# GpSimd instead of VectorE floors the rounding steps of four weight groups

**Profiler page.** The page is one execution under the profiler, slowest core; times in us unless marked ns, Lnnn a source line. Parts: engine busy times, 40 slices in busy tenths (PEclk is TensorE's granted clock), DMA queues, the critical chain, the costliest instruction groups (busy, mean ns, idle before and its releaser), DMA issues.

```text
span 151.2 us, 2933 instructions; the slowest of 8 cores (147.3 to 151.2 us)
## 1 busy us (share of the span) xinstructions
PE 131.1 (87%) x934; PEld 75.0 (50%) x934; DVE 123.5 (82%) x247; ACT 99.2 (66%) x252; POOL 69.5 (46%) x88
## 2 busy tenths in 40 slices
PE   5994759997978986799967997999999998979991
PEld 5872535675553332343322333543665665647781
DVE  1538937989999999979999989697769999998911
ACT  0515556594989999878999899699752632552310
POOL 7996588009205359797932082042405433131200
PEclk9999965999999999559999999599999999999999
DMA  5952876799999741650011111100021000000111
GB/s 90 233 192 69 156 178 150 146 269 195 280 202 267 144 123 38 150 143 0 2 28 32 37 35 32 44 2 0 4 47 52 2 0 0 4 27 0 35 35 52
DMA packets 14069, 13.21 MB, mean 87 GB/s; under 512 B 2776, under 2 KB 12436, under 8 KB 14055
## 3 DMA queue, kind: packets, MB, share of 16 engines
q1 hardware_dynamic: 13105, 12.14, 33.6%
q10 hardware_dynamic: 950, 0.90, 3.0%
HBM read 9.72 MB, written 3.31 MB: 86 GB/s over the span
## 4 chain that ended last, share of the span: by engine, by line
PE 49%; DVE 21%; ACT 18%; issue 9%; POOL 0%; DVEq 0%; ACTq 0%; POOLq 0%
ACT probs L875 13%; PE ps L1143 11%; PE ps L1170 11%; PE ps L1129 10%; PE ps L1201 5%; DVE neg_max L1308 4%; PE ps L1011 3%; PE ps L968 3%; DVE steps_home L1253 3%; DVE scaled_home L1249 2%; DVE temp_home L457 2%; PE ps L1183 2%; PE ps L1047 1%; DVE a_normed L1227 1%; DVE temp_home L1351 1%
## 5 line engine op out<-in xcount | busy, mean ns | idle before, releaser
L875 ACT ACTIVATE probs<-ps,neg_max 128x549 f32<-128x549 f32 x73 | 51.9, 721 | 10.4 <-DVE neg_max L1308 9.5
L1308 DVE TENSOR_REDUCE neg_max<-ps 128x1 f32<-128x549 f32 x73 | 49.8, 717 | 7.2 <-PE ps L1129 7.0
L1129 PE MATMUL ps<-v_stack,k_stack 128*128 128x275 bf16 (+3 forms) x132 | 24.2, 303 | 6.8 <-ACT probs L875 6.3
L1143 PE MATMUL ps<-probs,q_scaled 128*32 128x275 f32 (+6 forms) x340 | 26.3, 407 | 0.8 <-ACT kvq L776 0.4
L1170 PE MATMUL ps<-w_gate_up_t,x_home 128*128 128x352 f32 (+2 forms) x80 | 24.1, 480 | 1.3 <-ACT x_home L776 1.3
L1129 PEld LDWEIGHTS ps<-v_stack,k_stack 128*128 128x128 bf16 (+1 forms) x132 | 8.4, 103 | 24.5 <-ACT probs L875 19.0
L1170 PEld LDWEIGHTS ps<-w_gate_up_t,x_home 128*128 128x128 f32 (+2 forms) x80 | 12.6, 179 | 9.3 <-ACT x_home L776 2.2
L1143 PEld LDWEIGHTS ps<-probs,q_scaled 128*32 128x32 f32 (+1 forms) x340 | 9.0, 112 | 13.2 <-issue 9.8
L875 ACT ACTIVATION_READ_ACCUMULATOR probs<-ps,neg_max 128x1 f32 x73 | 15.0, 205 | 0.0
L1201 PE MATMUL ps<-w_down_t,kvq_w_home 128*128 128x256 f32 (+5 forms) x72 | 12.6, 348 | 0.1
L1011 PE MATMUL ps<-kvq_w_home,a_normed_t 128*128 128x256 f32 x48 | 12.5, 397 | 0.0
(11 more groups left out here) (116 smaller groups left out, 214.0 us busy)
## 6 DMA issues: line engine op xcount, KB each, us to landing
w_raw<-w_rows_dram SPq DMA_DIRECT2D x4, 352.0 KB, 6.7
v_stack<-split_scratch SPq DMA_DIRECT2D x18, 68.6 KB, 3.8
k_stack<-split_scratch SPq DMA_DIRECT2D x18, 68.6 KB, 2.7
split_scratch<-kv_parts SPq DMA_DIRECT2D x3, 384.0 KB, 5.4
h_rows<-txt_dram SPq DMA_DIRECT2D x7, 128.0 KB, 4.7
kvq_w_home<-wkvq_dram ACTq DMA_DIRECT2D x3, 256.0 KB, 6.4
tok_w_home<-tok_wt_dram SPq DMA_DIRECT2D x2, 384.0 KB, 6.6
w_raw<-down_rows_dram SPq DMA_DIRECT2D x2, 352.0 KB, 7.4
```

Of the source, the lines that this page charges most:

```text
L875: act.activation(pt[:, g % PROBS, :], unit_scores(g), ACT.Exp, bias=negmax[:, qi % 2, n:n + 1], accum_out=zsum[:, qi % 2, n:n + 1]).then_i ...
L1129: mm = pe.matmul(bank(2 * slot + f, rows, o, o + s1 - s0, base), weights, columns, start=True, stop=True)
L1143: mm = pe.matmul(bank(b, 32, 0, s1 - s0, 32 * e), qs[lo:lo + k, s, c, j, :], pt[lo:lo + k, slot_of(qi, u), s0:s1], start=(c == 0), stop=(c ...
L1308: dve.tensor_reduce(negmax[:, qi % 2, n:n + 1], unit_scores(g), AX_X, ALU.max, negate=True)\
```

**Starting point.**

| | us |
|---|---|
| time, median of 3 runs (lowest to highest) | 153.97 (153.88 to 154.17) |
| profiled execution, its time | 152.98 |
| its span on the slowest core (all cores 147.3 to 151.2) | 151.2 |
| TensorE matmuls busy | 131.1 (87%) |
| VectorE busy | 123.5 (82%) |
| ScalarE busy | 99.2 (66%) |
| GpSimd busy | 69.5 (46%) |

**Computes.**

```python
h = tokens_of(x)                       # patches @ W + b, with cls and positions: 37 rows
h = concatenate([h, txt], axis=1)      # 549 rows of 256
h = h + attention(layernorm(h))        # 16 heads of 16, softmax over 549
h = h + ffn(layernorm(h))

def fp4_quant_dequant(x):              # blocks of 16 along the last axis
    scale = max(max(abs(xb)) / 6.0, 1e-12)
    xn = xb / scale
    idx = searchsorted(_MID, abs(xn))  # _MID  0.25 0.75 1.25 1.75 2.5 3.5 5.0
    return _GRID[idx] * sign(xn) * scale   # _GRID 0 0.5 1 1.5 2 3 4 6

def ffn(x):                            # the three weights are 704 x 256 or 256 x 704
    gate, y = fp4_linear(x, w_gate), fp4_linear(x, w_up)
    return fp4_linear(silu(gate) * y, w_down)   # fp4_linear quantises both operands
```

**Change tried.** The floor of groups 0, 2, 3 and 4 moves from VectorE's list to GpSimd's, directly ahead of the add on GpSimd. It is written as a minimum with 8 x FLAT, which is above every value that the steps take, and a maximum with FLAT, in one instruction. Groups 1 and 5, and the rows of the feed-forward part, stay as they are.

```diff
 turn_x.3>1 load_raw.1 take_q.1 turn_x.2>2
-w_floor.0 load_feed.4 middle.1 store_q.1 w_add.0 move_normed.2 move_normed.3
+load_feed.4 middle.1 store_q.1 w_floor_p.0 w_add.0 move_normed.2 move_normed.3
...
-w_abs.3 w_floor.2 score.26 w_scale.5 score.27 exp.25 w_add.2 max.26 move_sums.0.1 invert.1.0 score.28 exp.26
+w_abs.3 score.26 w_scale.5 score.27 exp.25 w_floor_p.2 w_add.2 max.26 move_sums.0.1 invert.1.0 score.28 exp.26
...
-score.31 max.30 load_q.3 move_w.0 w_quant.2 load_q.4 max.31 exp.30 w_scale.4 w_floor.3 exp.31 score.32 w_inverse.4
-score.33 w_add.3 move_q.2 invert.1.1 max.32
+score.31 max.30 load_q.3 move_w.0 w_quant.2 load_q.4 max.31 exp.30 w_scale.4 exp.31 score.32 w_inverse.4
+score.33 w_floor_p.3 w_add.3 move_q.2 invert.1.1 max.32
...
-max.38 weigh.1.1.0>6 exp.37 score.39 w_floor.4 exp.38 max.39 score.40 w_add.4 weigh.1.1.1 move_sums.1.0 max.40
+max.38 weigh.1.1.0>6 exp.37 score.39 exp.38 max.39 score.40 w_floor_p.4 w_add.4 weigh.1.1.1 move_sums.1.0 max.40
...
         def floored(stage, k):
-            return int((stage + "_floor", (k,)) in words)
+            return int((stage + "_floor", (k,)) in words or (stage + "_floor_p", (k,)) in words)
...
+            def floor(q):
+
+                pool.wait_ge(q.done, Q_STEPS)
+                pool.tensor_scalar(q.steps, q.steps, 8.0 * FLAT, FLAT, ALU.min, ALU.max).then_inc(q.done, 1)
+
...
-                 "w_norm": lambda r: w_norm(pool, r), "w_add": lambda r: add_steps(w_of(r)),
+                 "w_norm": lambda r: w_norm(pool, r), "w_floor_p": lambda r: floor(w_of(r)), "w_add": lambda r: add_steps(w_of(r)),
```

More of the change, by code:

```diff
@@ L69 @@
 load_temps.2 w_norm_d.0 proj_q.1>0 load_temps.4 take_v.1 a_norm.2 high.1 store_q.0 w_abs.0 rest.1 store_parts.0
-turn_x.3>1 load_raw.1 take_q.1 turn_x.2>2 w_floor.0 load_feed.4 middle.1 store_q.1 w_add.0 move_normed.2 move_normed.3
+turn_x.3>1 load_raw.1 take_q.1 turn_x.2>2 load_feed.4 middle.1 store_q.1 w_floor_p.0 w_add.0 move_normed.2 move_normed.3
 score.0 score.1 max.0 low.1 load_q.0 score.2 exp.0 max.1 w_take.0 store_parts.1 score.3 exp.1 max.2 load_temps.3
@@ L85 @@
 weigh.0.1.1 max.24 weigh.0.1.2 exp.23 w_max.5 load_feed.0 score.25 weigh.0.1.3 exp.24 max.25 load_feed.2 weigh.0.1.4
-w_abs.3 w_floor.2 score.26 w_scale.5 score.27 exp.25 w_add.2 max.26 move_sums.0.1 invert.1.0 score.28 exp.26
+w_abs.3 score.26 w_scale.5 score.27 exp.25 w_floor_p.2 w_add.2 max.26 move_sums.0.1 invert.1.0 score.28 exp.26
 max.27 turn_q.2>7 store_sums.0 max.28 scale_q.1.0 score.29 exp.27 w_take.2 max.29 exp.28 score.30 w_max.4 exp.29
-score.31 max.30 load_q.3 move_w.0 w_quant.2 load_q.4 max.31 exp.30 w_scale.4 w_floor.3 exp.31 score.32 w_inverse.4
-score.33 w_add.3 move_q.2 invert.1.1 max.32 score.34 load_v.3 turn_w.2>6 max.33 exp.32 scale_q.1.1 max.34 exp.33
+score.31 max.30 load_q.3 move_w.0 w_quant.2 load_q.4 max.31 exp.30 w_scale.4 exp.31 score.32 w_inverse.4
+score.33 w_floor_p.3 w_add.3 move_q.2 invert.1.1 max.32 score.34 load_v.3 turn_w.2>6 max.33 exp.32 scale_q.1.1 max.34 exp.33
 score.35 w_take.3 w_inverse.5 weigh.1.0.0>7 exp.34 max.35 move_w.2 load_k.3 weigh.1.0.1 exp.35 w_norm_d.4 weigh.1.0.2
 w_norm.5 w_abs.4 score.36 score.37 max.36 score.38 w_quant.3 weigh.1.0.3 load_attn.0 max.37 exp.36 weigh.1.0.4
-max.38 weigh.1.1.0>6 exp.37 score.39 w_floor.4 exp.38 max.39 score.40 w_add.4 weigh.1.1.1 move_sums.1.0 max.40
+max.38 weigh.1.1.0>6 exp.37 score.39 exp.38 max.39 score.40 w_floor_p.4 w_add.4 weigh.1.1.1 move_sums.1.0 max.40
 exp.39 score.41 weigh.1.1.2 max.41 exp.40 score.42 residual.0 weigh.1.1.3 exp.41 max.42 w_take.4 score.43 c_stats.0
```

**Forecast.** The prediction took VectorE and ScalarE both to limit the attention loop. It summed 153.97 - 0.45 (freed VectorE time) + 0.15 (GpSimd's charge) to about 153.7 us, with 152.9 to 154.8 us in 8 cases of 10.

**Effect.** Change in run time: +0.63%.

Over 20 executions beside 20 of the kernel before, the change had a median of 155.08 us against 153.95 us; the ratio is 1.0063, with a 95% interval of 1.0035 to 1.0091. It is slower by 0.5 to 1.4 us. A second series of 14 gave 155.00 against 153.79 us and 1.0065 [1.0027, 1.0104].

The account below looks back on a forecast made before the run.

Parts of the forecast that it names:

- GpSimd's pass costs 0.7 to 1.7 us: On GpSimd, each moved floor, a one-input pass on 128x704, was estimated at 0.7 to 1.7 us.
- GpSimd's list keeps up: At group 2's transpose, the tightest user, a slack of 1.3 us between GpSimd's product and TensorE's start should just hold.
- 0.3 to 1 us of each new pass pushes the list back: Ahead of GpSimd's adds, the part of each new pass not fitting into idle time delays GpSimd's list, some 0.3 to 1 us.
- The strongest way to slower that was named: GpSimd pass near 2.5 us, group 2's product late for TensorE: 0.3 to 0.8 us lost, 154.6 us; slower by over 0.2%: 0.31.
- VectorE's freed 1.55 us bring 0.4 to 0.5 us: In attention, three floors leaving VectorE free 1.55 us; about a quarter to a third reaches the end, 0.4 to 0.5 us.
- More passes side by side cost, with all else on GpSimd, 0.1 to 0.2 us: Charge of 0.1 to 0.2 us for GpSimd's added work, including more passes that run beside VectorE's.
- the idle time that the prediction counted as free room: GpSimd idle before its adds, waiting for VectorE's floor: 1.75, 0.55 and 1.03 us, where part of the new pass fits.
- the floor of group 0, which the prediction counted as nothing: The floor near 20 us, ahead of a stretch that waits for TensorE, was counted as gaining nothing.

**Why the prediction was wrong.**

The prediction was 153.7 us, faster than 153.97 us, in 152.9 to 154.8 us. The kernel became slower by 0.63% (interval 0.35 to 0.91%), to a median of 155.08 us.

**The main cause.** It is a collision between VectorE and GpSimd that the change sets up, worth 0.42 us on every core; that is the part of the 0.94 us, by which the mean span of all cores grew, that the runs pin down. With the floor of group 2 off VectorE, GpSimd no longer waits for it and starts its add of that group at 54.57 us and not at 55.82, and the next small instruction on VectorE, the scale of group 5 on 44 columns, comes after the add has started and not before. It then lasts until the add has ended: 1.40 us and not 0.18, ending at 56.29 us where the add ended at 56.24. The maxima of attention queue behind it, ScalarE sits idle 0.36 us, and the step from exponential 24 to 26 (of the 73 of attention, counted from 0) grows from 2.41 to 2.83 us on every core. Moving group 2 alone gave the same 2.83 us; moving the other three without it gave 2.41; keeping all four moved and putting only that scale one word earlier gave 2.41, and the mean span of all cores fell by 0.54 us, from 150.89 to 150.35 (before: 149.95). And with nothing moved to GpSimd, but the scale placed behind the next maximum so that it met the add, it took 0.78 us and the mean core span rose by 0.66 us. The Trainium skill, in "SBUF — State Buffer", section "Who interferes with whom", describes it: VectorE and GpSimd share a pair of ports under an exclusive lock, `tensor_scalar` on VectorE can take it when its operands allow, and whichever starts second "fully blocks". The traces here agree: the held instruction ended 0.04 to 0.06 us behind GpSimd's pass. The same section says that `tensor_reduce` never contends on trn2, and the maxima did keep 0.71 to 0.73 us beside GpSimd's passes.

**The steps of the prediction, one by one.**

- *GpSimd's pass costs 0.7 to 1.7 us.* Right: 0.77 us, near the short end, for one input against 1.67 us of the two-input add.
- *GpSimd's list keeps up.* Right in its outcome: the product of group 2 ended at 60.81 us, and its transpose started at 62.46 us. That 0.3 to 1 us of each new pass pushes the list back was not so: the three adds in attention started at 54.57, 61.64 and 70.13 us, where they had started at 55.82, 61.61 and 70.28 (core 0). The strongest way to slower that was named, a pass of 2.5 us that makes the group late, did not happen. The time went the other way by another road.
- *VectorE's freed 1.55 us bring 0.4 to 0.5 us.* Wrong where it could be read: the ten units of attention that hold the floors of groups 2 and 3 took 9.7 us, as before, with all four floors moved and the scale of group 5 kept out of the add. VectorE's freed time became waiting: its maximum at 56.04 us waited 0.61 us for TensorE, whose product had waited for ScalarE, against 0.27 us before. The prediction let a quarter to a third of it through; of the 1.03 us of these two floors none came through. A full ScalarE is not the whole reason, though: at the floor of group 3, ScalarE was busy 7.83 us of 10 and waited 0.48 us for VectorE, and without this floor VectorE waited 0.35 us for ScalarE and ScalarE still waited 0.48 us. What group 4's floor gave back was not separated.
- *More passes side by side cost, with all else on GpSimd, 0.1 to 0.2 us.* This is the term that failed. The scales of groups 5 and 4 grew by 1.2 and 0.4 us on every core, together 1.6 us of VectorE, so that most of the 2.07 us taken off it came back as waiting; 0.42 us reached attention's pace. The warning was in the trace of the kernel before: a scale of 44 columns that took 0.87 us at 16.30 us, ending within 0.04 us of GpSimd's pass beside it, when others took 0.18:

```profile
15.98 1.15 POOL L489 TENSOR_TENSOR kv_parts<-kv_rest,kv_parts 32x512 bf16<-32x512 f32 x1 [2.13 <-ACT kv_parts L776]
16.30 0.87 DVE L1236 TENSOR_SCALAR w_small<-w_small 128x44 f32<-128x44 f32 x1
```

**The floor on VectorE was also a gate.** GpSimd could not start an add before it, and the short scales stood just behind it or just ahead of it and ran while GpSimd was idle (1.75 and 0.55 us, the idle time that the prediction counted as free room). Leaving the four floors out on both engines shows this: with 2.07 us less on VectorE and nothing more on GpSimd, GpSimd's add of group 3 started at 61.04 us, the scale of group 4 behind it at 61.25 us took 1.50 us, and the step from exponential 30 to 32 grew by 0.8 us, to 3.17 us.

**What stays open.** The step accounts for 0.42 us of the 0.94 us that the mean core span grew by. In the profiles the rest shows in two places. One goes with TensorE's clock: cores on which it falls to the lower level once more, near 95 us (0.72 granted from 94 to 100 us, against 1.00), lose 1.2 to 1.4 us there, and they were 9 of 16 profiled cores with the change and 2 of 8 before. The other lies ahead of exponential 24, which the cores reached at a mean of 55.1 and 54.9 us in the two profiles of the change and of 54.0 us before. It holds the floor of group 0, which the prediction counted as nothing, but no run moved that floor alone, and the kernel with only the scale put later, the same as before up to there, took 54.7 us; so neither the floor nor chance is shown as its cause. That a delay of 0.42 us in attention is what brings more cores to the late clock stretch is not shown either: with group 2 alone moved, which has the same delay, none of eight had it and the time was not slower (ratio 0.994, 0.9885 to 0.9996, from four executions), and with the scale put earlier three of eight had it. Eight cores of one profile are few, and in the time of the slowest core the loss could not be told apart into its parts.

**What to carry to other kernels.**

Idle time of GpSimd beside short VectorE instructions is not free room. Before moving a pass there, list what VectorE will start during the new and the now earlier passes, and put instructions like `tensor_scalar` ahead of them; a wait is as long as what is left of the pass (1.2 us on an instruction of 0.18 us here). In a loop in which each engine waits for the next, time freed on one can turn into its own waiting, as 1.03 us of VectorE did here; look at what its next instruction will wait for, and not at its busy share. With differences of 0.5%, steps read from each core's timeline tell kernels apart that a dozen executions don't.

**What the runs showed of the hardware.**

- A GpSimd `tensor_scalar` with minimum and maximum in one instruction took 0.77 us on 128x704 float32, less than half of the 1.67 us of its two-input add on the same tile.
- A VectorE `tensor_scalar` on 128x44 float32 took 0.17 to 0.21 us clear of GpSimd's passes and 1.39 to 1.50 us when it started 0.2 to 0.3 us into GpSimd's 1.67 us add, the same on all eight cores of a profile within 0.01 us; VectorE's `tensor_reduce` on 128x549 kept its 0.71 to 0.73 us beside the same passes.
- Cores of one execution of one kernel part by TensorE's granted clock: in the kernel before, the two cores on which it fell again near 95 us took 50.3 us from exponential 24 to 72, the other six 48.4 to 49.8 us.
